# Hybrid block on eight cores: operand layouts, clearing, load order and filler products in one change

**Profile.** The page is one execution under the profiler, slowest core; times in us unless marked ns, Lnnn a source line. Parts: engine busy times, 40 slices in busy tenths (PEclk is TensorE's granted clock), DMA queues, the critical chain, the costliest instruction groups (busy, mean ns, idle before and its releaser), DMA issues.

```text
span 201.9 us, 4294 instructions; the slowest of 8 cores (198.7 to 201.9 us)
## 1 busy us (share of the span) xinstructions
PE 171.8 (85%) x1492; PEld 150.1 (74%) x1492; DVE 156.6 (78%) x436; ACT 82.3 (41%) x203; POOL 63.6 (31%) x89
## 2 busy tenths in 40 slices
PE   8919778777999997999999999999999788643963
PEld 8919667666989886888888889888888688532732
DVE  0797879998999999999979899888987664233451
ACT  2064877495756543532431432354122501430130
POOL 1031648997480250317015241142312020102000
PEclk9985999999999999999999999999999996755595
DMA  6799960000000000000000000000000000000000
GB/s 163 231 320 312 299 230 29 3 0 5 0 3 0 2 3 0 3 0 0 6 0 0 3 0 3 2 3 0 0 0 3 0 2 3 0 0 0 0 0 26
DMA packets 3956, 8.36 MB, mean 41 GB/s; under 512 B 480, under 2 KB 1760, under 8 KB 3680
## 3 DMA queue, kind: packets, MB, share of 16 engines
q1 hardware_dynamic: 3936, 8.10, 12.9%
HBM read 7.96 MB, written 0.13 MB: 40 GB/s over the span
## 4 chain that ended last, share of the span: by engine, by line
PE 47%; issue 19%; DVE 18%; POOL 10%; ACT 4%; DVEq 0%; POOLq 0%; ACTq 0%
PE EX L1055 18%; PE KB L1094 6%; PE S L849 5%; DVE wout_f L1542 3%; PE GB L908 2%; PE TT L972 2%; POOL we_f L434 2%; PE TT L1073 2%; POOL sbd L366 2%; PE EX L949 1%; PE TT L1015 1%; DVE hn L1396 1%; DVE wq_n L1486 1%; POOL rs_b L398 1%; ACT hb L639 1%
## 5 line engine op out<-in xcount | busy, mean ns | idle before, releaser
L1542 DVE SCALAR_TENSOR_TENSOR wout_f<-hb,gates,wout_f 128x256 f32<-128x256 f32 x63 | 31.8, 505 | 6.8 <-ACT hb L639 3.9
L1055 PE MATMUL EX<-we_hi,x_hi 128*128 128x512 f32 x72 | 31.1, 432 | 0.0
L639 ACT ACTIVATE hb<-EX 128x512 f32<-128x512 f32 x36 | 21.2, 598 | 22.3 <-PE EX L1055 22.2
L1055 PE MATMUL EX<-we_hi,x_lo 128*128 128x512 f32 x72 | 29.2, 405 | 0.0
L1055 PE MATMUL EX<-we_lo,x_hi 128*128 128x512 f32 x72 | 29.2, 405 | 0.0
L1094 PE MATMUL KB<-wb_hi,h_hi 128*128 128x256 f32 x50 | 15.5, 311 | 1.8 <-DVE h_lo L1580 1.6
L1055 PEld LDWEIGHTS EX<-we_hi,x_lo 128*128 128x128 f32 x72 | 14.0, 194 | 3.4
L1055 PEld LDWEIGHTS EX<-we_lo,x_hi 128*128 128x128 f32 x72 | 14.2, 198 | 2.2
L1055 PEld LDWEIGHTS EX<-we_hi,x_hi 128*128 128x128 f32 x72 | 14.1, 196 | 2.3
L1094 PE MATMUL KB<-wb_lo,h_hi 128*128 128x256 f32 x50 | 14.6, 292 | 0.0
L1094 PE MATMUL KB<-wb_hi,h_lo 128*128 128x256 f32 x50 | 14.6, 292 | 0.0
(11 more groups left out here) (234 smaller groups left out, 501.5 us busy)
## 6 DMA issues: line engine op xcount, KB each, us to landing
we_f<-in_wexp SPq DMA_DIRECT2D x2, 1024.0 KB, 14.9
xs<-in_x SPq DMA_DIRECT2D x1, 896.0 KB, 11.6
wqkv_f<-in_wqkv SPq DMA_DIRECT2D x2, 384.0 KB, 4.1
rw<-in_rows SPq DMA_DIRECT2D x1, 644.0 KB, 15.9
sbd<-in_wlast SPq DMA_DIRECT2D x2, 256.0 KB, 8.6
kT<-in_wlast SPq DMA_DIRECT2D x2, 256.0 KB, 10.1
c<-in_cst SPq DMA_DIRECT2D x1, 330.5 KB, 7.3
wproj_f<-in_wproj SPq DMA_DIRECT2D x1, 256.0 KB, 8.0
```

Of the source, the lines that this page charges most:

```text
L639: act.activation(hb[:, g, :], EX[:, g % 2, :], ACT.Gelu_apprx_tanh).then_inc(f_gelu, 1)
L1055: last = pe.matmul(EX[:, g % 2, :], h[:, P * k:P * k + P], w[:, k, group(g)], start=(k == 0 and i == 0), stop=(k == KH - 1 and i == 2))
L1542: dve.scalar_tensor_tensor(out=acc[:, e % 2, :], in0=h, scalar=gates[:, e:e + 1], in1=acc[:, (e + 1) % 2, :], op0=ALU.mult, op1=ALU.add).t ...
```

**Timings so far.**

| | before |
|---|---|
| median of 3 runs | 206.07 us |
| the profiled execution's own time | 203.74 us |
| span of its slowest core | 201.9 us (the eight: 198.7 to 201.9) |
| TensorE matmul busy | 171.8 us (85%), 1492 instructions |
| VectorE busy | 156.6 us (78%), 436 instructions |
| ScalarE busy | 82.3 us (41%), 203 instructions |
| GpSimd busy | 63.6 us (31%), 89 instructions |
| mean granted TensorE clock, slowest core | 0.922 |
| bytes loaded and stored | 8.36 MB |

**Computes.**

```python
# attention a, chunks of 128 tokens, 16 heads of 16
h   = rmsnorm(layernorm(x), qkv_norm_w)
q, k, v = h @ ternary(qkv_w).T
o   = scale * ((q k^T * decay_mask) v + (q * lam_t) S);  S = lam_T * S + (k * lam_rev)^T v
x  += rmsnorm(rmsnorm(o, norm_w), proj_norm_w) @ ternary(proj_w).T
# mixture: top 2 of 8, all experts computed
x  += sum_e gates[e] * gelu(layernorm(x) @ expert_w[e] + expert_b[e]) @ out_w + out_b
# attention b, 16 heads of 16, causal, no decay
q, k = (h fq1)(h fq2), (h fk1)(h fk2) of the projected h;  v = h @ wv.T
o   = q (sum of earlier k^T v) + (q k^T masked) v
x  += rmsnorm_per_head(o) @ wo.T
# the mixture again
```

**Modification.** Loads: tile 0 and the identity now come right behind the qkv weights, the constants are split, the tokens come in three parts, and the weights to be folded stand ahead of the expert weights. The clearing of the padded value tiles moves from VectorE to GpSimd. Queries of attention a are made transposed by the projection (weights held, tokens moved), in eight products of 128 columns in place of four of 256; q and k are no longer scaled by the root of the variance, v takes the reciprocal of the variance instead, on VectorE. Two of the three ternary parts of the qkv weights are finished by ScalarE. The own tile's head products are packed four to the array and give the output transposed; its sums of squares come from TensorE, and what is turned is the scale and not the output. `warm_up` calls are rearranged, and eight `keep_clock` calls of 2, 1, 5, 5, 10, 4, 7 and 4 products of ones (38 in all) stand in the last stretch, in front of calls that wait. The call lists of all engines are reordered throughout.

```diff
@@ loads
+            sp.dma_start(xs[:, 0, :], x_t[:, 0, :]).then_inc(ld_x0, 16)
+            sp.dma_start(ident, cst[:, C_ID:C_ID + P]).then_inc(ld_id, 16)
             sp.dma_start(sm[:], small).then_inc(ld_sm, 16)
-            sp.dma_start(xs[:, 0, :], x_t[:, 0, :]).then_inc(ld_x0, 16)
             sp.dma_start(rw[:, 0:R_B1], rows[:, 0:R_B1].to_broadcast([P, R_B1])).then_inc(ld_norms, 16)
-            sp.dma_start(c[:], cst).then_inc(ld_c, 16)
+            sp.dma_start(c[:, C_DIFF:C_END], cst[:, C_DIFF:C_END]).then_inc(ld_c, 16)
+            sp.dma_start(xs[:, 1:3, :], x_t[:, 1:3, :]).then_inc(ld_x1, 16)
+            sp.dma_start(xs[:, 3:NT, :], x_t[:, 3:NT, :]).then_inc(ld_x, 16)
             sp.dma_start(wproj_f[:], wproj).then_inc(ld_wproj, 16)
-            sp.dma_start(xs[:, 1:NT, :], x_t[:, 1:NT, :]).then_inc(ld_x, 16)
+            for to, w in ((bd, bdiag), (wq_n, wq), (wk_n, wk)):
+                sp.dma_start(to[:], w).then_inc(ld_fold, 16)
...
@@ GpSimd
-            def roots(n0, n1, m):
...
+            def pad_values():
+                blocks = vz[:].rearrange("p n (g b d) -> p (n g) b d", b=4, d=DH)
+                pool.memset(blocks[:, :, 1:3, :], 0.0).then_inc(s_pad, 1)
...
@@ ScalarE
+            def ternary(i):
+                act.wait_ge(s_clipped, i + 1)
...
+                act.activation(wqkv_t[:, :, D * i:D * i + D], tern[:, :, D * i:D * i + D], ACT.Identity,
+                               bias=shift[:, 0:1]).then_inc(s_third, 1)
...
             def evac_qkv(n):
-                since(act, p_rs, 1 if n == 0 else 2 if n < 4 else 3)
                 since(act, p_proj, n + 1)
+                act.activation(qT[:, n], p_banks(n)[1][:, 0:D].rearrange("p (k t) -> p k t", k=KH), ACT.Copy).then_inc(p_qT, 1)
...
-                act.activation(qk[:, n % 2], p_banks(n)[1], ACT.Copy, scale=rs_a[:, n:n + 1]).then_inc(p_qk, 1)
+                act.activation(qk[:, n % 2], p_banks(n)[1][:, D:2 * D], ACT.Copy).then_inc(p_qk, 1)
+                since(act, p_rs, 1 if n == 0 else 2 if n < 4 else 3)
...
@@ TensorE, project(n)
-                for i, to in enumerate((turned[:, 0:D], turned[:, D:2 * D], values[:, D:2 * D])):
+                for f in range(KH):
+                    for k in range(KH):
...
+                        for h in (h_hi, h_lo):
+                            pe.matmul(turned[:, P * f:P * f + P], wqkv_t[:, k, P * f:P * f + P], h[:, P * k:P * k + P],
+                                      start=(k == 0 and h is h_hi), stop=(k == KH - 1 and h is h_lo))
+                for i, to in ((1, turned[:, D:2 * D]), (2, values[:, D:2 * D])):
...
@@ TensorE, turn_qk(n)
-                for m in range(2):
-                    for f in range(KH):
-                        last = pe.transpose(p_banks(n)[1][:, D * m + P * f:D * m + P * f + P],
-                                            qk[:, n % 2, D * m + P * f:D * m + P * f + P], ident)
+                for f in range(KH):
+                    last = pe.transpose(p_banks(n)[1][:, D + P * f:D + P * f + P], qk[:, n % 2, P * f:P * f + P], ident)
...
@@ TensorE, own tile
-            def heads_own(half):
...
-                for m in range(8 * half, 8 * half + 8):
-                    h = head_of(m // 4, m % 4)
-                    last = pe.matmul(TA[:, DH * h:DH * h + DH], pr[:, m, :], v_own[:, DH * h:DH * h + DH],
-                                     start=(m == 0), stop=False, skip_group_check=True)
...
+            def heads_own():
+
+                pe.wait_ge(a_p, 2 * LAST + 2)
...
+                for f in range(KH):
+                    for e in range(2):
+                        for j in range(4):
+                            last = pe.matmul(TA[ROWS * j:ROWS * j + ROWS, P * f:P * f + P],
+                                             padded(0)[:, 4 * f + j, e, :], pr[:, 4 * j + 2 * f + e, :],
+                                             start=(f == 0 and e == 0), stop=False, skip_group_check=True)
...
+            def sums_own():
+                pe.wait_ge(b_sq, 1)
+                for f in range(KH):
+                    last = pe.matmul(GB[:, D + 8 * f:D + 8 * f + 8], sq_o[:, f, :], c[:, C_BLOCK:C_BLOCK + P:DH],
+                                     start=True, stop=True)
...
@@ TensorE, the list: front
             warm_up(4)
             warm_up(6)
-            warm_up(18)
+            warm_up(6)
+            warm_up(1)
             sum_magnitudes(0)
+            warm_up(6)
             turn_h(0)
-            sum_magnitudes(1)
+            warm_up(9)
             project(0)
...
@@ TensorE, the list: end
-            heads_own(1)
+            heads_own()
             state_b(7)
+            keep_clock(2)
             inter_b()
-            turn_z()
+            keep_clock(1)
+            sums_own()
+            keep_clock(5)
+            turn_r()
+            keep_clock(5)
             project_out(8)
+            keep_clock(10)
             turn_x(8)
+            keep_clock(4)
             router(8)
             experts(8, 0)
             experts(8, 1)
             experts(8, 2)
             experts(8, 3)
+            keep_clock(7)
             turn_a(8)
+            keep_clock(4)
             mix_out(8)
...
@@ VectorE, the scale of v and the own tile's norm
+            def value_scales(n0, n1, m):
+                dve.wait_ge(p_var, m + 1)
+                dve.reciprocal(rs_a[:, n0:n1], var_a[:, n0:n1]).then_inc(p_pow, 1)
...
-                dve.scalar_tensor_tensor(out=r2[:], in0=r2[:], scalar=1.5, in1=r1[:], op0=ALU.add,
+                wide = [P, HEADS, DH]
+                dve.scalar_tensor_tensor(out=z2.rearrange("p (h d) -> p h d", d=DH), in0=r2[:].unsqueeze(2).to_broadcast(wide),
+                                         scalar=1.5, in1=r1[:].unsqueeze(2).to_broadcast(wide), op0=ALU.add,
                                          op1=ALU.mult).then_inc(b_newton, 1)
...
@@ VectorE, the list: front
             magnitudes(0)
-            pad_values()
             magnitudes(1)
```

More of the change, by code:

```diff
@@ L199, in build @@
         rs_b = sb("rs_b", [P, 1])
-        z2, sq, xc, sq_f = (wqkv_f[:].rearrange("p k n -> p (k n)")[:, D * i:D * i + D] for i in range(4))
+        z2, o_own, xc, sq_f = (wqkv_f[:].rearrange("p k n -> p (k n)")[:, D * i:D * i + D] for i in range(4))
         kl = wqkv_f[:].rearrange("p k n -> p (k n)")[:, D * 4:D * 6].rearrange("p (i n) -> p i n", i=2)
@@ L209, in build @@
         slots = we_f[:].rearrange("p k n -> p (k n)").rearrange("p (i d) -> p i d", d=D)
-        x2, x2_own, f1, f2, kk, q_own, k_own, v_own, v_b = (slots[:, i, :] for i in range(9))
+        x2, x2_own, f1, f2, kk, q_own, k_own, v_b = (slots[:, i, :] for i in range(8))
         bn = slots[:, 10:12, :]
@@ L244, in build @@
         st_out = sem("st_out")
+        s_sumw1 = sem("s_sumw1")
+        b_o = sem("b_o")
+        ld_id = sem("ld_id")
+        ld_x1 = sem("ld_x1")
+        s_third = sem("s_third")
         p_st, p_mv, p_var, p_pow, p_rs, p_hn, p_hT, p_hi, p_lo = (
@@ L772, in _ @@
-            tanh(3)
-            hi_a(2)
+            hi_x(3)
             gelu(3, 0)
             gelu(3, 1)
+            tanh(3)
+            copy_values(0)
+            hi_a(2)
             hi_b(1)
+            gelu(3, 2)
+            gelu(3, 3)
             hi_z(5)
-            gelu(3, 2)
             squares_o(5)
-            gelu(3, 3)
             hi_x(4)
+            copy_values(1)
+            tanh(4)
+            gelu(4, 0)
+            hi_z(6)
+            squares_o(6)
             hi_a(3)
-            tanh(4)
@@ L998, in sums, with turn_r @@
                 last.then_inc(a_ss, 1)
-            def turn_z():
-                pe.wait_ge(a_z2, 1)
-                for k in range(KH):
-                    last = pe.transpose(TA[:, P * k:P * k + P], z2[:, P * k:P * k + P], ident)
+            def sums_own():
+                pe.wait_ge(b_sq, 1)
+                for f in range(KH):
+                    last = pe.matmul(GB[:, D + 8 * f:D + 8 * f + 8], sq_o[:, f, :], c[:, C_BLOCK:C_BLOCK + P:DH],
+                                     start=True, stop=True)
+                last.then_inc(b_red, 1)
+            def turn_r():
+                pe.wait_ge(b_newton, 3)
+                for f in range(KH):
+                    last = pe.transpose(GB[:, P * f:P * f + P], z2[:, P * f:P * f + P], ident)
                 last.then_inc(a_zT, 1)
@@ L1158, in _ @@
             turn_h(2)
+            sum_magnitudes(1)
+            project(1)
+            fold(0)
+            state_products(0)
             turn_qk(0)
-            state_products(0)
-            project(1)
             project(2)
@@ L1220, in _ @@
             project_out(3)
+            router(2)
             sums(3)
-            router(2)
             turn_qk(7)
             experts(2, 0)
-            turn_b(0)
             experts(2, 1)
             turn_a(1)
-            project_k(0)
+            experts(2, 2)
+            turn_b(0)
+            experts(2, 3)
             mix_out(1)
-            experts(2, 2)
```

(205 more changed lines are left out.)

560 lines of the change are left out of this document (247 added, 313 removed).

**Outcome.** Change in run time: -5.0%.

The changed kernel takes 196.02 us (median; 194.41 to 197.94) against 206.07 us; the ratio is 0.950, 95% interval 0.944 to 0.956, so it is 10 us faster. In the execution that left the profile the cores of one die ran longer than the others, so rows of after come from cores 0 and 1, on the other die.

The account below looks back on a forecast made before the run. Limits: the wait for the mean magnitude in front, TensorE in the middle, a serial low-clock chain at the end. 206.1 - 2 (front) - 6 (end) = 198 us, put at 197.5 for closed gaps; range 193 to 202.

Parts of the forecast that it names:

- The fillers should hold the clock near 1.0: Serial end from 175 us: TensorE's clock rises from 0.50 and 0.70, shrinking busy time by 1.6 and 3.2 us.
- The end gives 6 us: Last stretch: higher clock and packed head products, less the norm's cost, together save 6 us.
- the ten microseconds ahead of 175 us with packed head products: Just ahead of the serial end: should give 1.5 us more.
- the wide step of the norm: In the end: costs back 0.3 us.
- The mean magnitude comes 3.3 us sooner, and 2 us of that are carried: Front: no clearing on VectorE (1.76 us), no sum queued behind warm-ups (1.54 us); 2 us reach the end.
- Over the middle I count nothing: Middle: TensorE is busy 49.3 of 50 us at full clock, so no gain was counted.
- gaps that the new order may close: In between front and end: some gaps may close, taking the forecast from 198 to 197.5 us.
- Two transposes out, four short products in, for nothing: Middle, per tile: two transposes removed and four short products added on TensorE, counted as nothing.
- The strongest way to the other side: Clock stays low, 38 fillers cost 0.43 us each, gaps open mid-kernel: about 208 us; slower by over 0.5%: 0.06.

**Why the total came as predicted and its parts did not.**

The change made the kernel 10.05 us faster (206.07 to 196.02 us). The forecast was 197.5 us, 8.6 faster. The largest single cause is the filler products, which hold TensorE's clock in the serial end: 4.1 us. The rest was gained ahead of the experts of unit 7 and has two parts of about equal size. One is the start, with the clearing moved off VectorE and the warm-ups rearranged: 2.9 us on core 0 by the time of unit 7. The other is the reordered call lists with the earlier load of the folding weights and the new operations in them: 2.8 us. Between the medians of the eight cores these two are 2.1 and 2.4 us.

- "The fillers should hold the clock near 1.0": right. The clock of the last stretch went from between 0.50 and 0.70 to 1.00, and filler products alone, put into the kernel before, shortened that stretch from 28.3 to 24.1 us on core 0 and the whole to 199.4 us, a ratio of 0.970. Without the fillers the changed kernel's stretch was 28.2 us again. The Trainium skill's page "TensorE: Matmul & The Clock Gate" says under "What's actually happening" that "the default state is throttled, and activity releases the throttle"; the traces agree, with 0.71 without the fillers and 1.00 with them.
- "The end gives 6 us": too much by two. The forecast had 4.8 us for the clock, 1.5 us for the ten microseconds ahead of 175 us with packed head products, and 0.3 us of cost for the wide step of the norm. The 1.5 us did not come: from unit 7's experts to the last value product nothing was gained (23.6 and 23.5 us on core 0), and behind it the packed heads save 0.4 us while the norm costs 0.5. The clock gave 4.0 to 4.2 us. It was oversized in part because busy time was halved where the clock was half: products of 256 columns start 0.213 us apart at half clock and 0.117 at full clock, so one shrinks to 0.55 and not to 0.50. By that the 4.8 us become about 4.3, an estimate.
- "The mean magnitude comes 3.3 us sooner, and 2 us of that are carried": the first number missed, the second was near. The mean came 1.5 us sooner on core 0 and 2.2 on core 1, since with the clearing gone VectorE waits for the second half of the weights (1.25 us on core 1): the load was the next limit. The start was not partly swallowed either: with clearing and warm-ups put back, the mean came 1.9 us later on core 0, the first projection 1.6, the experts of unit 7 2.9, and the whole kernel took 198.5 us. What the forecast did not count is that with warm-ups right ahead of it the first projection runs at full clock, its products 0.11 us apart and not 0.21.
- "Over the middle I count nothing": this step failed. TensorE is busy 49.3 and 49.4 of 50 us from 100 to 150 us in the two kernels, which says nothing of the 39 us between the first projection and the first experts, where it had 32.3 busy us in 38 before (core 0) and 32.0 in 36 after. There the changed kernel gained 3.1 us on core 0, and 1.1 more by unit 7. Some 1.4 us of these 4.2 go back when the start is put back, and the other 2.8 are left for lists, loads and operations. The forecast had half a microsecond for gaps that the new order may close, and no term for the folding of weights, which went from 31 and 36 us to 19 and 25 us.
- "Two transposes out, four short products in, for nothing": right as far as it was tried. A projection of a tile takes 2.08 us against 1.66, its transposes 0.38 against 0.79; with the old form put back into the new lists the first experts started within 0.2 us of their place on core 1. Behind them that kernel lost 3.2 us on core 1, at the place in ScalarE's list where the old form's evacuation had been put, and the whole took 197.4 us.
- The strongest way to the other side, a clock that stays low and fillers at half clock in front of real work, did not come in the changed kernel: they ran at 0.22 us each at full clock, and none is seen to delay what follows. With fillers alone in the kernel before, the clock had fallen to 0.50 ahead of the end on two of eight cores, and there the first fillers did run at half clock; they delayed real work by some 0.1 us, and the stretch still was 1.3 us shorter than without fillers. In another run nine warm-ups behind a late wait ran at half clock, and the first projection started at 17.9 us.

What the reordering gives is shown only so far. With the new operations, and the end's fillers, in the old lists and loads, the kernel took 205.6 us, as much as before; with the folding weights alone loaded late, in the new lists, it took 204.3 us, since TensorE stood 9.5 us at the first fold; with folding and its loads alone moved early, in the old lists, it took 213.0 us. So, as far as was tried, the lists and the load order gain only together, and neither has a price of its own. Which calls of the new lists matter most wasn't tried. So it was partly luck that the total was right: an end that was oversized by 2 us stood against a middle that had next to none and a start that was a little too small.

**What to carry to other kernels.**

In a serial end, read the granted clock before anything else: some dozens of products that nobody reads, in waits that the engine has anyway, took 4 us off the serial end of the kernel before with no other change. Read it on all cores, too: on two of eight the clock had fallen before the fillers came. An order of calls belongs to the durations and landings it was made for, so price operations, lists and loads together, and be wary of moving one call: an in-order engine passes its wait to all that stands behind. When a cost is taken off the front, ask what lands next; here it was the second half of the same weights.

**What the runs showed of the hardware that was not expected.**

Full clock does not quite halve a product. Products of the attention's projection out, before (core 0, half clock) and after (core 1, full clock), in the timeline of TensorE:

```profile
178.64 0.41 PE L1015 MATMUL TT<-wo_hi,z_hi 128*128 128x256 f32 x1
178.85 0.41 PE L1015 MATMUL TT<-wo_hi,z_lo 128*128 128x256 f32 x1
```

```profile
172.26 0.28 PE L1034 MATMUL TT<-wo_hi,z_lo 128*128 128x256 f32 x1
172.38 0.28 PE L1034 MATMUL TT<-wo_lo,z_hi 128*128 128x256 f32 x1
```

Starts lie 0.21 us apart at half clock and 0.12 at full. Over the six products of each kernel it is 0.213 and 0.117 us. The first is 256 columns at one per cycle of 1.2 GHz; at 2.4 GHz they would be 0.107.

A small VectorE operation can cost 2 us beside GpSimd. The masking of half the decays on GpSimd, moved to 19.6 us by the change, and then the operation on two numbers per partition beside it with its neighbours (timelines of core 0 of after):

```profile
19.59 2.35 POOL L430 TENSOR_TENSOR decay<-decay,c 128x1024 f32<-128x1024 f32 x1 [2.16 <-ACT decay L559]
```

```profile
19.75 0.27 DVE L1490 TENSOR_SCALAR usc<-usc,wscale 128x1 f32<-128x1 f32 x1
19.94 2.02 DVE L1491 TENSOR_SCALAR wsq<-wsq,usc 128x2 f32<-128x2 f32 x1
21.87 0.41 DVE L1439 TENSOR_TENSOR h_lo<-S,h_hi 128x256 fp32r<-128x256 f32 x1
```

Its like at 19.36 us took 0.16 us; this one ends when GpSimd's does, at 21.9. The call at 19.75 us, on one number per partition, started beside the same GpSimd call and was not held. With the new operations in the old lists the same operation of GpSimd (34.40 to 37.19 us on core 1) ran beside the making of ternary weights that was shown above and took 2.57 us; before the change that one was over before GpSimd's began and took 0.84 us. The Trainium skill's page "SBUF — State Buffer", section "Who interferes with whom", says that VectorE in its two-port modes and GpSimd share a port pair, that whichever issues first has it for its whole instruction, and that the other is blocked until then; the traces agree with that, though no run here isolates the port. In the changed kernel the wait is paid: the low part of the next tile stands behind it, and TensorE waits 1.18 us for that before the projection. So an order also decides which VectorE call stands beside a long GpSimd one.

The clock can also fall in a stretch that has no change in it: with only the start put back, core 0 had 0.88 from 155 to 169 us and took 13.7 us from the end of unit 7's experts to the last value product, where the changed kernel's core 0 took 11.8 with this row:

```profile
152.00:166.00 14.00, 11.15 (x130) 9.49 (x130) 8.74 (x20) 4.96 (x10) 3.19 (x5) 1.00 0.01 2
```

About 0.4 us of the difference is a longer wait of TensorE for VectorE at the start of this stretch (1.25 against 0.88 us), and 1.5 us is the clock. The changed kernel shows both cases in one execution: five of its cores take 11.8 us and three take 13.3, with the same waits of 0.88 and 0.62 us ahead. Core 1 is one of the three:

```profile
153.00:165.00 12.00, 10.15 (x104) 9.00 (x106) 6.70 (x15) 2.07 (x6) 1.50 (x3) 0.86 0.01 2
```

With the start put back, seven of eight take 13.7 us. What decides between the two was not tried.
